# Attention with two heads side by side in two 64-row halves of the array, and its mask added there

**Trace summary.** The page is one execution under the profiler, slowest core; times in us unless marked ns, Lnnn a source line. Parts: engine busy times, 40 slices in busy tenths (PEclk is TensorE's granted clock), DMA queues, the critical chain, the costliest instruction groups (busy, mean ns, idle before and its releaser), DMA issues. The chain is left out here.

```text
span 1390.8 us, 22542 instructions
## 1 busy us (share of the span) xinstructions
PE 1219.1 (88%) x7226; PEld 890.5 (64%) x7226; DVE 844.3 (61%) x1410; ACT 563.7 (41%) x830; POOL 444.8 (32%) x543
## 2 busy tenths in 40 slices
PE   2799969999999999999999978968888689989797
PEld 1588855655555555555555347767777578878685
DVE  2566647677777777777776038736633056666477
ACT  1222210355555555555555733333433155555311
POOL 3343340011111111111111123111235367877563
PEclk9899975799999999999999979978989789999899
DMA  9022371021212111212220000030000178998645
GB/s 246 31 76 75 99 146 22 17 40 36 40 33 38 36 38 38 39 39 39 39 39 1 2 25 1 0 131 1 1 1 1 27 248 295 328 297 300 230 134 192
DMA packets 93598, 118.81 MB, mean 85 GB/s; under 512 B 28339, under 2 KB 53683, under 8 KB 93542
## 3 DMA queue, kind: packets, MB, share of 16 engines
q1 hardware_dynamic: 82694, 91.20, 23.7%
q0 software_dynamic: 8544, 24.67, 5.9%
q10 hardware_dynamic: 2304, 2.23, 0.6%
HBM read 82.35 MB, written 35.18 MB: 85 GB/s over the span
## 5 line engine op out<-in xcount | busy, mean ns | idle before, releaser
L637 DVE TENSOR_REDUCE negmax<-m_ps 128x1 f32<-128x512 f32 (+3 forms) x608 | 387.3, 661 | 147.4 <-PE m_ps L714 68.9
L617 ACT ACTIVATE probs<-s_ps 128x1024 f32<-128x1024 f32 (+3 forms) x384 | 301.3, 811 | 301.7 <-PE s_ps L729 298.5
L714 PE MATMUL m_ps<-k_stack,q_stack 96*128 96x512 f32 (+3 forms) x768 | 277.7, 415 | 20.2 <-PEq L79 7.7
L594 POOL TENSOR_SCALAR_AFFINE_SELECT probs<-probs 128x512 f32<-128x512 f32 x128 | 81.2, 635 | 518.0 <-ACT probs L617 518.0
L714 PEld LDWEIGHTS m_ps<-k_stack,q_stack 96*128 96x128 f32 x768 | 143.0, 204 | 154.2 <-DVE negmax L637 132.8
L729 PE MATMUL s_ps<-q_stack,k_stack 98*128 98x512 f32 (+3 forms) x768 | 216.4, 367 | 0.9 <-ACT probs L617 0.8
L743 PE MATMUL o_ps<-probs,v_cur 128*32 128x512 f32 (+3 forms) x1536 | 165.6, 503 | 14.6 <-ACT o_sb L604 12.7
L729 PEld LDWEIGHTS s_ps<-q_stack,k_stack 98*128 98x128 f32 x768 | 127.9, 193 | 60.5 <-ACT probs L617 38.0
L1372 PE MATMUL bo_ps<-vb,gate 128*128 128x128 f32 x576 | 93.2, 304 | 19.7 <-POOL gate L1149 12.3
L1372 PEld LDWEIGHTS bo_ps<-vb,gate 128*128 128x128 f32 x576 | 84.5, 214 | 31.0 <-issue 14.0
L718 PE MATMUL m_ps<-mask_r,ident_r 128*128 128x128 f32 (+2 forms) x352 | 94.9, 270 | 0.0
(11 more groups left out here) (260 smaller groups left out, 2309.2 us busy)
## 6 DMA issues: line engine op xcount, KB each, us to landing
AN<-in_ew_dram SPq DMA_DIRECT2D x93, 256.0 KB, 4.1
q_stack<-qk_turned SPq DMA_DIRECT2D x128, 128.0 KB, 4.1
slot_y<-y_out SPq DMA_DIRECT2D x31, 512.0 KB, 5.7
qk_turned<-qkT_h SPq DMA_DIRECT2D x16, 320.0 KB, 2.6
qk_turned<-qkT_l SPq DMA_DIRECT2D x16, 320.0 KB, 3.1
Y<-in_X_dram SPq DMA_DIRECT2D x4, 1024.0 KB, 12.3
k_stack<-qk_turned SPq DMA_DIRECT2D x64, 64.0 KB, 2.2
x_rows<-AN SPq DMA_DIRECT2D x1, 4096.0 KB, 12.9
```

The costliest lines, as they stand in the source:

```text
L594: nc.gpsimd.affine_select(out=blk, in_=blk, compare_op=ALU.is_ge, fill=0.0, base=0, pattern=[[0, G], [1, P]], channel_multiplier=-1).then_ ...
L617: nc.scalar.activation(probs[u % 3][:, 2 * hp:2 * hp + 2, off:], s_ps[hp][:, :, off:], ACT.Exp).then_inc(s["exped"], 1)
L637: nc.vector.tensor_reduce(negmax[:, sc, h:h + heads, tb], m_ps[m % 2][:, 0:heads * w].rearrange("p (h s) -> p h s", h=heads), AX.X, ALU.ma ...
L714: last = nc.tensor.matmul(bank[:, j * w:(j + 1) * w], qs[par][0:SHIFT_ROW, h + j, tb * P:(tb + 1) * P], ks[par][0:SHIFT_ROW, sc * CH:sc * ...
```

**Old kernel.**

| | before |
|---|---|
| time, median of 3 runs | 1387.93 us (1386.13 to 1394.5) |
| the profiled execution | 1392.66 us, span 1390.8 us |
| TensorE matmul busy | 1219.1 us (88%) |
| TensorE weight load busy | 890.5 us (64%) |
| VectorE busy | 844.3 us (61%) |
| ScalarE busy | 563.7 us (41%) |
| GpSimd busy | 444.8 us (32%) |

**Computes.**

```python
Bs, Ts, C = X.shape
Q = apply_rope((X @ Wq).reshape(Bs, Ts, H, dh))        # H = 32, dh = 16
K = apply_rope((X @ Wk).reshape(Bs, Ts, Hkv, dh))      # Hkv = 8
V = (X @ Wv).reshape(Bs, Ts, Hkv, dh)
scores = jnp.einsum('bkgtd,bksd->bkgts', Qh, Kh) / jnp.sqrt(jnp.float32(dh))   # g: 4 query heads
scores = jnp.where(causal[None, None, None], scores, -jnp.inf)
attn = jax.nn.softmax(scores, axis=-1)
out = jnp.einsum('bkgts,bksd->bkgtd', attn, Vh)
...
return out @ Wo
```

**Patch.**

- Q and K are stacked twice, in rows 0 to 63 and 64 to 127. Each half holds three blocks of 16 rows (high x high, high x low, low x high; the block low x low is gone), and the two rows of the negated maximum at 48 and 49. The lower half holds the even heads and the upper half the odd heads.
- Products for the maxima are issued in pairs, one for each half, into two banks of m_ps; 19 pairs stand for the 38 banks. Those of the first and of the fifth query block's 128 diagonal columns share one pair. The scores of two heads are a pair likewise.
- The causal mask is added by products with 64-row halves of the identity: for each pair of banks two products of the full diagonal block's width in columns, and two of its last 64 columns.
- m_ps has three banks, used as a ring; the transposes take their turn in it, and t_ps is gone.
- In a unit the order is now: a pair for the maxima, the scores of all four heads, the rest of the pairs, P·V, the transposes.

```diff
-STACK = 4 * DH
-SHIFT_ROW = 96
+TILE = 64
+SHIFT_ROW = 3 * DH
 ROWS = SHIFT_ROW + 2
...
-            act.dma_start(r.mask[:], d["mask"]).then_inc(s["const_in"], 16)
+            for j in range(2):
+                rows = slice(TILE * j, TILE * (j + 1))
+                act.dma_start(r.mask[rows], d["mask"].rearrange("(a p) s -> p a s", a=2)).then_inc(s["const_in"], 16)
+                act.dma_start(r.unit[rows], d["ident"].rearrange("(a p) s -> p a s", a=2)).then_inc(s["const_in"], 16)
...
-            nc.vector.tensor_copy(r.ident_r[:], r.ident[:]).then_inc(s["idr"], 1)
-            nc.vector.tensor_copy(r.mask_r[:], r.mask[:].rearrange("p (a s) -> p a s", a=1).broadcast_to([P, G, P])).then_inc(s["idr"], 1)
+            dve.wait_ge(s["const_in"], 128)
+            nc.vector.tensor_copy(r.unit_r[:], r.unit[:]).then_inc(s["idr"], 1)
+            nc.vector.tensor_copy(r.mask_lo[:], r.mask[:, 0:1].broadcast_to([P, G, P])).then_inc(s["idr"], 1)
+            nc.vector.tensor_copy(r.mask_hi[:], r.mask[:, 1:2, TILE:P].broadcast_to([P, G, TILE])).then_inc(s["idr"], 1)
...
-def pad_stacks(nc, q_stack, k_stack, padded):
-
-    nc.gpsimd.memset(f32(k_stack[STACK:SHIFT_ROW]), 0.0).then_inc(padded, 1)
-    nc.gpsimd.memset(f32(k_stack[SHIFT_ROW:ROWS]), 1.0).then_inc(padded, 1)
-    nc.gpsimd.memset(f32(q_stack[STACK:SHIFT_ROW]), 0.0).then_inc(padded, 1)
+def pad_stack(nc, k_stack, padded):
+
+    for j in range(2):
+        nc.gpsimd.memset(f32(k_stack[TILE * j + TILE // 2:TILE * (j + 1)]), 1.0).then_inc(padded, 1)
 
 
 def load_q_stack(sp, r, stack, b, kv, tc, loaded):
 
-    for j, half in enumerate((0, 0, 1, 1)):
-        sp.dma_start(f32(stack[DH * j:DH * j + DH, :, tc * CH:(tc + 1) * CH]),
-                     r.qk_dram[half, bass.ds(kv * (G * DH), G * DH), bass.ds(b * T + tc * CH, CH)].rearrange(
-                         "(h c) t -> c h t", c=DH)).then_inc(loaded, 16)
+    for j in range(2):
+        for part, half in enumerate((0, 0, 1)):
+            row = TILE * j + DH * part
+            sp.dma_start(f32(stack[row:row + DH, :, tc * CH:(tc + 1) * CH]),
+                         r.qk_dram[half, bass.ds(kv * (G * DH), G * DH), bass.ds(b * T + tc * CH, CH)].rearrange(
+                             "(p j c) t -> j c p t", j=2, c=DH)[j]).then_inc(loaded, 16)
...
-def max_units():
-
-
-    out = []
-    for tb in range(TB):
+def max_pairs():
+
+    early, late = [], [((0, 0), (CH // P, 1))]
+    for tb in range(1, TB):
         for sc in range(tb * P // CH + 1):
             w = min((tb + 1) * P - sc * CH, CH)
-            heads = 4 if w <= CH // 4 else 2 if w <= CH // 2 else 1
-            out += [(tb, sc, h, heads, w) for h in range(0, G, heads)]
-    return sorted(out, key=lambda m: m[0] >= CH // P)
+            if w == P:
+                continue
+            heads = [(0, 1)] if w <= CH // 2 else [(0,), (1,)]
+            (early if tb < CH // P else late).extend((tb, sc, hps, w) for hps in heads)
+    return early, late
...
+    BANKS = 3
...
+    def beside(g, u):
+
+        if u < TAIL:
+            later, first, last = 1, share(u) + HEAD, share(u + 1) + HEAD
+        else:
+            later, first, last = 2, share(u) - share(TAIL), share(u + 1) - share(TAIL)
+        if isinstance(g, int) and g + later >= NG:
+            return []
+        return [("pair", later, p) for p in range(first, last)]
+
...
+    def ring_of(g):
+
+
+        slots, at = {}, 0
+        for u in range(NU):
+            near = beside(g, u)
+            for what in near + turns(g, u):
+                slots[what] = at
+                at += 2 if what[0] == "pair" else 1
+        return slots, at
...
+            def max_pair(slot, bank, p):
+                pair = PAIRS[p]
+                for j in range(2):
+                    src = m_ps[(bank + j) % BANKS]
+                    if len(pair) == 2:
+                        out, wide = negmax[:, :, j, :, 0], src[:].rearrange("p (c h s) -> p c h s", c=2, h=2)
+                    else:
+                        tb, sc, hps, w = pair
+                        out = negmax[:, sc, j, hps[0]:hps[-1] + 1, tb - sc * (CH // P)]
+                        wide = src[:, 0:len(hps) * w].rearrange("p (h s) -> p h s", h=len(hps))
+                    dve.wait_ge(s["filled"], slot + j + 1)
+                    nc.vector.tensor_reduce(out, wide, AX.X, ALU.max, negate=True).then_inc(s["drained"], 1)
...
-            def max_scores(g, k, par, m):
-                tb, sc, h, heads, w = M[m]
-                if m == 0:
-                    if isinstance(g, int) and 0 < g < NBUF:
-                        pe.wait_ge(s["padded"], 3 * g)
+            def max_pair(slot, bank, g, k, par, p):
+                pair = PAIRS[p]
                 loads = k if par == 0 else k + 1
-                if m == 0 and not (isinstance(g, int) and g == 0):
-                    pe.wait_ge(k_in[par], 64 * loads)
-                    pe.wait_ge(q0_in[par], 64 * loads)
-                if m == M_LATE and not (isinstance(g, int) and g == 0):
-                    pe.wait_ge(q1_in[par], 64 * loads)
-                if not (isinstance(g, int) and g == 0 and m < 2):
-                    pe.wait_ge(s["m_read"], NM * g + m - 1)
-                diag = tb * P - sc * CH
-                bank = m_ps[m % 2]
-                for j in range(heads):
-                    last = nc.tensor.matmul(bank[:, j * w:(j + 1) * w], qs[par][0:SHIFT_ROW, h + j, tb * P:(tb + 1) * P],
-                                            ks[par][0:SHIFT_ROW, sc * CH:sc * CH + w], start=(j == 0),
-                                            stop=(diag >= CH and j == heads - 1), skip_group_check=True)
+                if p == 0 and not (isinstance(g, int) and g == 0):
+                    pe.wait_ge(k_in[par], 96 * loads)
+                    pe.wait_ge(q0_in[par], 96 * loads)
+                if p == M_LATE and not (isinstance(g, int) and g == 0):
+                    pe.wait_ge(q1_in[par], 96 * loads)
+                if len(pair) == 2:
+                    parts = [(tb, sc, hp, P) for tb, sc in pair for hp in range(2)]
+                    diag, masks = 0, 4
+                else:
+                    tb, sc, hps, w = pair
+                    parts = [(tb, sc, hp, w) for hp in hps]
+                    diag, masks = tb * P - sc * CH, len(hps)
+                last = [None, None]
+                for i, (tb, sc, hp, w) in enumerate(parts):
+                    for j in range(2):
+                        if i == 0 and not (isinstance(slot, int) and slot + j < BANKS):
+                            pe.wait_ge(s["drained"], slot + j - BANKS + 1)
+                        last[j] = nc.tensor.matmul(
+                            m_ps[(bank + j) % BANKS][:, i * w:(i + 1) * w],
+                            qs[par][TILE * j:TILE * j + SHIFT_ROW, hp, tb * P:(tb + 1) * P],
+                            ks[par][TILE * j:TILE * j + SHIFT_ROW, sc * CH:sc * CH + w], start=(i == 0),
+                            stop=(diag >= CH and i == len(parts) - 1), skip_group_check=True)
                 if diag < CH:
-                    last = nc.tensor.matmul(bank[:, 0:heads * w].rearrange("p (h s) -> p h s", h=heads)[:, :, diag:diag + P],
-                                            r.ident_r[:], r.mask_r[:, 0:heads], start=False, stop=True,
-                                            skip_group_check=True)
-                last.then_inc(s["m_scored"], 1)
+                    for half, mask in enumerate((r.mask_lo, r.mask_hi)):
+                        for j in range(2):
+                            rows = slice(TILE * j, TILE * (j + 1))
+                            out = m_ps[(bank + j) % BANKS][:, 0:len(parts) * w].rearrange("p (h s) -> p h s", h=masks)
+                            last[j] = nc.tensor.matmul(out[:, :, diag + TILE * half:diag + P], r.unit_r[rows, half],
+                                                       mask[rows, 0:masks], start=False, stop=(half == 1),
+                                                       skip_group_check=True)
+                for j in range(2):
+                    last[j].then_inc(s["filled"], 1)
 
             def scores(g, u, hp, par):
                 tc, sb, off = width(u)
                 if not (isinstance(g, int) and g == 0 and u == 0):
                     pe.wait_ge(s["exped"], 2 * NU * g + 2 * u + hp - 1)
                 for j in range(2):
-                    h = 2 * hp + j
-                    last = nc.tensor.matmul(s_ps[hp][:, j, off:], ks[par][:, sb * P:(sb + 1) * P],
-                                            qs[par][:, h, tc * CH + off:(tc + 1) * CH], start=True, stop=True)
+                    rows = slice(TILE * j, TILE * j + ROWS)
+                    last = nc.tensor.matmul(s_ps[hp][:, j, off:], ks[par][rows, sb * P:(sb + 1) * P],
+                                            qs[par][rows, hp, tc * CH + off:(tc + 1) * CH], start=True, stop=True)
                 last.then_inc(s["scored"], 1)
...
+
+                def pair(what):
```

(130 more changed lines are left out.)

135 lines of the change are left out of this document (68 added, 67 removed).

**Predicted.** TensorE was taken to pace the attention loop, busy 231.29 of 240 us, coupled with VectorE. Taking 68 us of VectorE's 147.4 us idle from 1388 us gave 1320 us, range 1275 to 1372 us.

**Effect.** The edit saved 3.1% of the run time.

The changed kernel takes 1348.56 us (median of 4 executions, 1336.86 to 1356.88) beside 1389.73 us for the kernel before on the same chip: a ratio of 0.9692, 95% interval 0.9636 to 0.9747. It is faster by 41 us. Medians and ranges here are of all executions, while the ratios leave out a slower state, seen in some executions, that lasts some per cent longer at a lower granted clock.

What follows compares the result with a forecast made beforehand.

Steps and rivals of the forecast that it cites:

- P·V between two pairs: Attention loop: in-order TensorE still puts P·V there, so only a little under half of 147.4 us was counted.
- A third bank loosens the coupling.: Attention loop, m_ps: TensorE and VectorE wait less for each other, though banks fill two at a time; no separate size.
- If the halves stream side by side, some 247 us of matmul time goes.: TensorE's products for maxima (277.7 us) and scores (216.4 us), paired in two array halves, lose some 247 us.
- So TensorE stops pacing and VectorE takes over.: Attention loop: VectorE, its 608 reduces unchanged, becomes the pacer; the possible gain is close to 147.4 us, not 247.
- A little under half of the 147.4 us idle before the reduces, 68 us.: VectorE's idle time before its maximum reduces in attention: 147.4 x 0.46, about 68 us, is won.
- The strongest way to the other side, 1425 us, with loads that do not overlap,: TensorE weight loads set the pace; 352 more mask products cost about 49 us; slower by over 1%: chance 0.09.
- The mask, taken at three quarters of its 94.9 us at best: Causal mask on TensorE: four narrower products per two banks instead of two, side by side; three quarters of 94.9 us stays.

**Why the prediction held in its number and missed in its steps.**

The forecast was 1320 us (1275 to 1372), faster with a chance of 0.82; the measured 1348.56 lies inside the range and on the right side. Of the forecast 68 us, 41 came. That the time lies in the range is in good part luck: 30.3 us of it came from the order of the products, to which the sum gave nothing, and 11.3 us from ahead of attention, which the sum left out, while the halves, on which it was built, cost 9.1 us in attention.

- **The main cause.** Most of the 41 us comes from the new order of a unit's products: the scores of all four heads, then the remaining maxima, then P·V, where before P·V stood between the scores of two heads and those of the other two. With three banks and pairs but the array's whole height and the old order the kernel took 1384.9 us, 0.4% less than the kernel before; with the new order alone added, 1356.5 us. (The order was changed by itself only at the whole height, not with the halves.) In the traces the stretch with attention went from 775.7 to 768.8 to 738.5 us. The prediction gave the order no gain at all: it named P·V between two pairs as a brake. From 260 to 740 us the order in fact took 46.0 us off VectorE's waits for the maxima's banks (131.7 to 85.7), put 23.4 us of waits for transposes in their place, and over the whole kernel took away the 12.7 us that TensorE waited ahead of P·V for its output bank. Why VectorE waits less is argued, from the more even spacing of the fills, and not shown.
- **"A third bank loosens the coupling."** It did not by itself: with ring and pairs alone the idle time before the reduces was 160.4 us over the whole kernel (147.4 before), with the new order added 114.2.
- **"If the halves stream side by side, some 247 us of matmul time goes."** They do stream side by side: four score products of 512 columns, 98 rows tall, took 1.09 us in the whole array; in halves, 50 rows tall and at full clock, the changed kernel needed 0.63 us:

```profile
308.61 0.63 PE L825 MATMUL s_ps<-q_stack,k_stack 50*128 50x512 f32 x4
```

  The page "TensorEngine Tiling (Array Packing)" of the Trainium skill, section "Key Properties", states that different tiles can execute weight loads and matmuls in parallel; this row agrees. But only 115.5 us of busy time went (494.1 to 378.6), since part of it ran at half clock.
- **"So TensorE stops pacing and VectorE takes over."** This is the step that failed. It took the clock of 1.00 for given. With less for TensorE to stream, in shorter products, the clock averaged 0.86 in the loop. In stretches at 1.00 the forecast was good: VectorE was busy 16.25 and 16.53 of 20 us in two of them, instead of 14.7. At 0.59 it was 11.37 and TensorE, busy 20.00 of 20, was the pacer again. So in attention the halves did not pay: the changed kernel needed 9.1 us more there than the one with whole-height products. Fourteen rows of zeros in each half, which add no columns, took the clock to 0.95 and the kernel to 1320.5 us. A second loss comes with the halves: three times in the loop TensorE loads no weights for 3.1 to 3.6 us with no wait shown, and its matmuls stand still for 7.9 us in all, which happens in no kernel at the whole height. The kernel with the taller products has these stops too, so they alone do not explain the clock's fall to 0.86.
- **A little under half of the 147.4 us idle before the reduces, 68 us.** The term was mis-sized: it measured 27.2 us (147.4 to 120.2).
- **Missing from the sum: the start.** In the traces 11.3 us went before the projections began, 9.6 of them because two VectorE instructions no longer stood still beside GpSimd (6.36 to 0.17 us, 3.96 to 0.55 us). With both stalls put back the projections began at 50.2 us instead of 40.5, but the execution as a whole did not get measurably longer. The dropped clearing of zero rows stands in the diff, and a row of the timeline would have priced it.
- **The strongest way to the other side, 1425 us, with loads that do not overlap,** did not come: weight loads of the maxima fell from 143.0 to 117.5 us of busy time though one took 226 ns instead of 204, so loads do overlap. Its sum was also off: 1388 and 49 make 1437 us, not 1425. The mask, taken at three quarters of its 94.9 us at best, stands at 81.8 and 72.9 us in rows that overlap each other, partly at half clock, so it gave nothing back that these rows show.

Summed: ring and pairs 6.9, order 30.3, halves and the clock they lost -9.1, start 11.3, the rest 3.3; together 42.7 us, the difference of the two spans. Each term is a difference of single profiled executions; the medians bear out the order (28 us), while the terms for ring, halves and the rest lie within the spread of a kernel's own executions.

**What to carry to other kernels.**

Price a change that relieves TensorE at both levels of its clock: if the loop has to run at 1.00 for the gain, look at what the change leaves for TensorE and try taller products, here rows of zeros worth 28 us, before giving the gain up. Where TensorE fills banks that another engine drains, try the order of its products first: what lies between two fills, and what stands ahead of a product that needs a bank copied out. Here a new order was worth 28 us and a third bank with pairs 0.4%; that it is the even spacing that pays is likely, not shown. A change that touches several things deserves a run for each, because the one that its name speaks of (here the halves) need not be the one that pays.

**What the runs showed of the hardware that was not expected.**

- The granted clock stood at 1.2 GHz for 240 us in which TensorE was busy all the time, when the products for maxima, mask and scores, 48 to 64 rows tall, all went to one half of the array (P·V, 128 rows by 32 columns, and the transposes ran among them as in the other kernels). With products 96 and 98 rows tall (mask 128) in their place and TensorE busy 475 of 480 us it stood at 2.4 GHz.
- Rows of zeros count: 62 and 64 rows instead of 48 and 50, all added rows of Q zero, took the clock in the loop from 0.86 to 0.95.
- Three times in its loop the changed kernel's TensorE stands still, with nothing shown that it waits for:

```profile
409.61 0.41 PEld L803 LDWEIGHTS m_ps<-k_stack,q_stack 48*128 48x128 f32 x2 [3.57 <-issue]
...
519.68 0.30 PEld L803 LDWEIGHTS m_ps<-k_stack,q_stack 48*128 48x128 f32 x2 [3.24 <-issue]
```

  and a third time at 622.5 us. The loop has more instructions now (TensorE 7578, 7226 before, in the whole kernel), and the queue that loads instructions carried 60 packets instead of 32. All kernels in halves of the array carried 60 or more such packets, and none at the whole height had a stop of over 0.8 us in its loop; but the one with all heads in one half carried 60 too and had none of over 1.7 us. In the trace the clock is low after each of these stops (0.59 from 420 to 440 us), but also in stretches without one (0.58 from 280 to 300, 0.65 from 460 to 480 us). With the taller products, whose stops are as long, it is below 0.9 only in the three stretches of 20 us that follow them (0.67, 0.74, 0.74). Whether instruction loading is what TensorE waits for was not tried.
- A VectorE instruction of 0.17 us took 6.36 us beside a large GpSimd one, ending with it.
